# Attention of a vision-transformer kernel: order of scores, weights and values re-pipelined

**Profile.** One profiled execution on the slowest core, in us unless ns is written; L12 is line 12 of the kernel. 1 busy time (PEld: TensorE's weight loads), 2 busy tenths in 40 slices (PEclk: granted clock), 3 DMA queues, 4 the chain that ended last, 5 costly groups with the idle time before them and its releaser, 6 DMA issues. The chain is left out here.

```text
span 2833.1 us, 52941 instructions
## 1 busy us (share of the span) xinstructions
PE 2348.1 (83%) x15478; PEld 1515.8 (54%) x15478; DVE 2002.5 (71%) x3197; ACT 1471.9 (52%) x2410; POOL 1337.8 (47%) x994
## 2 busy tenths in 40 slices
PE   4889889889889874788998898899886388988886
PEld 2445556556556553444555565565555255555554
DVE  4873876876876863794578768777776377777776
ACT  3454555555656552355455565565554255555553
POOL 0341744744754663143347546546646244444442
PEclk9999999999999996998999999999998699999998
DMA  3000000000010013200000100100102423232320
GB/s 87 23 30 1 8 16 16 15 30 15 15 30 15 15 31 83 67 23 16 8 1 16 30 15 15 30 15 15 30 22 56 109 83 85 80 87 70 82 79 19
DMA packets 89508, 104.76 MB, mean 37 GB/s; under 512 B 30797, under 2 KB 66902, under 8 KB 89388
## 3 DMA queue, kind: packets, MB, share of 16 engines
q1 hardware_dynamic: 73836, 72.81, 9.1%
q0 software_dynamic: 13376, 30.34, 3.9%
q10 hardware_dynamic: 2176, 0.01, 0.0%
HBM read 62.28 MB, written 45.21 MB: 38 GB/s over the span
## 5 line engine op out<-in xcount | busy, mean ns | idle before, releaser
L929 POOL TENSOR_TENSOR arena<-arena 128x512 f32 (+1 forms) x512 | 798.5, 1595 | 172.4 <-ACT arena L1001 162.1
L667 PE MATMUL ps<-arena 128*128 (+5 forms) x2112 | 730.8, 346 | 68.4 <-DVE arena L1526 40.3
L668 PE MATMUL ps<-arena 128*128 (+5 forms) x2112 | 728.5, 345 | 0.0
L669 PE MATMUL ps<-arena 128*128 (+5 forms) x2112 | 726.9, 344 | 0.0
L1108 PE MATMUL ps<-arena 128*128 (+1 forms) x2048 | 576.7, 282 | 178.5 <-DVE arena L1012 177.0
L1012 DVE SCALAR_TENSOR_TENSOR arena<-arena 128x512 f16<-128x512 f16 (+1 forms) x512 | 477.1, 934 | 319.7 <-ACT arena L968 220.5
L1017 DVE TENSOR_TENSOR arena<-arena 128x512 f32<-128x512 f32 x512 | 535.0, 1045 | 62.3 <-ACT arena L976 53.1
L1109 PE MATMUL ps<-arena 128*128 (+1 forms) x2048 | 576.6, 282 | 0.0
L1110 PE MATMUL ps<-arena 128*128 (+1 forms) x2048 | 575.9, 281 | 0.0
L976 ACT ACTIVATE arena<-ps 128x512 f32 (+1 forms) x512 | 302.8, 591 | 404.4 <-DVE arena L1012 303.9
L968 ACT ACTIVATE arena<-arena 128x512 f16 (+1 forms) x512 | 322.6, 630 | 193.1 <-PE ps L1110 106.1
(11 more groups left out here) (231 smaller groups left out, 2523.5 us busy)
## 6 DMA issues: line engine op xcount, KB each, us to landing
arena<-in_L_ffn_w SPq DMA_DIRECT2D x18, 1024.0 KB, 11.4
token_rows<-arena SPq DMA_DIRECT2D x16, 1026.0 KB
arena<-in_xT SPq DMA_DIRECT2D x18, 512.0 KB, 4.6
residual_rows<-arena SPq DMA_DIRECT2D x16, 512.0 KB, 2.9
arena<-residual_rows SPq DMA_DIRECT2D x16, 512.0 KB, 4.4
out_tokens<-arena SPq DMA_DIRECT2D x16, 512.0 KB
arena<-token_rows,arena POOLq DMA_INDIRECT x88, 4.0
out_tokens<-arena POOLq DMA_INDIRECT x88, 2.6
```

The lines of the kernel that those rows point to most:

```text
L667: nc.tensor.matmul(out, x_hi, y_hi, start=start and i == 0, stop=False)
L668: nc.tensor.matmul(out, x_hi, y_lo, start=False, stop=False)
L669: last = nc.tensor.matmul(out, x_lo, y_hi, start=False, stop=stop and i == len(parts) - 1)
L929: pool.tensor_tensor(x, x, g.m[:], ALU.subtract).then_inc(s.sub, 1)
```

**Starting point.**

| what | value |
|---|---|
| time, median of 3 runs (range) | 2834.77 us (2833.23 to 2836.54) |
| span of the profiled execution | 2833.1 us (its own time is this span) |
| TensorE busy | 2348.1 us (83%) |
| VectorE busy | 2002.5 us (71%) |
| ScalarE busy | 1471.9 us (52%) |
| GpSimd busy | 1337.8 us (47%) |
| mean granted TensorE clock from 290 to 955 us | 0.96 |

**Reference program.**

```python
# x: (2, 64, 64, 256); one class token and 4096 image tokens of width 256 per image
h = linear(depthwise_conv3x3(batchnorm(x)))            # tokenizer
h = concat([cls_tok, h])                               # N = 4097 rows
z = layernorm(h)
Q, K, V = z @ Wq + bq, z @ Wk + bk, z @ Wv + bv        # one head of 256
h = h + softmax(Q @ K.T / sqrt(256)) @ V
z = layernorm(h)
idx = argmax(softmax(z @ gate_w + gate_b))             # 8 experts, capacity 1.25 T / 8
h = h + prob * (relu(z @ w1[idx] + b1[idx]) @ w2[idx] + b2[idx])   # 0 where over capacity
```

**Change tried.** Queries no longer stay in SBUF: the tokenizer stores each block of them to DRAM, and the attention loads one block at a time. The room goes to eight weight buffers in place of three. The order of TensorE runs scores 3 to 8 tiles ahead of the values and makes the first two tiles of the next block behind the last values. The maximum stays in its own PSUM bank (6), so scores alternate between two banks, 4 and 5; VectorE takes the running maximum from PSUM and also does the subtraction. The factor 2^14 goes into the shift, so the low half is a plain subtraction, done by GpSimd. VectorE's steps for the finished block are spread over the tiles, and the loops over tiles are written out.

```diff
@@ tokenizer: ScalarE writes the high half of the queries to q_out, GpSimd the low half, SyncE stores them
+            def store_queries(i, k):
+                sp.wait_ge(s.p_lo, i * 6 + 4)
+                sp.dma_start(g.queries[i], g.q_out[:, k].rearrange("p h c q -> p (h c q)"))\
+                    .then_inc(s.q_out[k], 16)
@@ attention, SyncE
+            def queries(j):
+                wait(sp, s.qk, j * NT)
+                wait(sp, s.ck_made, j)
+                settle(g, sp)
+                sp.dma_start(g.q[:].rearrange("p c q -> p (c q)"), g.queries[j]).then_inc(s.q_in, 16)
@@ GpSimd
-            def subtract(j, t):
-                x = g.panel[:, t]
-                pool.tensor_tensor(x, x, g.m[:], ALU.subtract).then_inc(s.sub, 1)
+            def low(j, t):
+                pool.wait_ge(s.p_hi2, (j - 1) * NT + t + 1)
+                k = t % AHEAD
+                pool.tensor_tensor(g.pl[:, k], g.panel[:, t], g.ph[:, k], ALU.subtract).then_inc(s.p_lo2, 1)
@@ ScalarE
+            def weight(j, t):
+                act.wait_ge(s.sub, (j - 1) * NT + t + 1)
+                x = g.panel[:, t]
+                nc.scalar.activation(x, x, ACT.Exp, scale=g.score[:]).then_inc(s.p_exp, 1)
+            def high(j, t):
+                i = (j - 1) * NT + t
+                wait(act, s.pv, i - (AHEAD - 1))
+                act.wait_ge(s.p_exp, i + 1)
+                nc.scalar.activation(g.ph[:, t % AHEAD], g.panel[:, t], ACT.Copy).then_inc(s.p_hi2, 1)
+            def keep(j, t):
+                wait(act, s.p_lo2, (j - 1) * NT + t + 1)
                 act.wait_ge(s.qk, j * NT + t + 1)
+                nc.scalar.activation(g.panel[:, t], ps[:, 4 + t % 2], ACT.Copy).then_inc(s.kept, 1)
@@ ScalarE, order of a block
+                for t in range(NT + 2 if scores or values else 0):
+                    if values and t < NT:
+                        weight(j, t)
+                    if values and 1 <= t <= NT:
+                        high(j, t - 1)
+                    if scores and t >= 2:
+                        keep(j, t - 2)
@@ VectorE
-            def low(j, t, k):
-                dve.wait_ge(s.p_hi2, (j - 1) * NT + t + 1)
-                nc.vector.scalar_tensor_tensor(out=g.pl[:, k], in0=g.panel[:, t], scalar=P_SCALE, in1=g.ph[:, k],
-                                               op0=ALU.mult, op1=ALU.subtract).then_inc(s.p_lo2, 1)
+            def subtract(j, t):
+                i = (j - 1) * NT + t
+                if t == 0:
+                    dve.wait_ge(s.m_ps, j)
+                dve.wait_ge(s.kept, i + 1)
+                x = g.panel[:, t]
+                nc.vector.tensor_tensor(x, x, ps[:, MAXBANK], ALU.subtract).then_inc(s.sub, 1)
             def largest(j, t):
+                if t:
+                    dve.wait_ge(s.maxed, j * NT + t)
                 dve.wait_ge(s.kept, j * NT + t + 1)
-                nc.vector.tensor_tensor(g.r[:], g.r[:], g.panel[:, t], ALU.max)
-                dve.drain().then_inc(s.maxed, 1)
+                if t == 0:
+                    nc.vector.tensor_copy(g.r[:], ps[:, 4]).then_inc(s.maxed, 1)
+                else:
+                    nc.vector.tensor_tensor(g.r[:], ps[:, 4 + t % 2], g.r[:], ALU.max).then_inc(s.maxed, 1)
@@ VectorE, order of a block
+                for t in range(3 if values else 0):
+                    subtract(j, t)
...
+                for t in range(NT):
                     if scores:
                         largest(j, t)
+                    if values and t + 3 < NT:
+                        subtract(j, t + 3)
...
+                        epilogue(n, t)        # expert choice ends at t == 27, slots at t == 29
@@ TensorE
+            def score(j, t):
+                if t == 0:
+                    pe.wait_ge(s.q_in, j * 16 + 16)
+                wait(pe, s.maxed, j * NT + t - 1)
...
+            def value(j, t):
+                first, last, k = t == 0, t == NT - 1, t % AHEAD
+                pe.wait_ge(s.p_lo2, (j - 1) * NT + t + 1)
...
+                for t in range(NT):
+                    if n is not None:
+                        epilogue(j, n, t, scores)      # t == 21: waits for the expert choice
+                    if values:
+                        value(j, t)
+                    if values and scores:
+                        for made in range(made, min(NT, t + 3 + min(5, t // 2))):
+                            score(j, made)
+                        made = min(NT, t + 3 + min(5, t // 2))
+                        if t == 25:
+                            turn_largest(j, n)
+                        if t == 28:
+                            spread_largest(j)
+                if more:
+                    score(j + 1, 0)
+                    score(j + 1, 1)
```

More of the change, by code:

```diff
@@ L14 @@
+import math
 import concourse.bass as bass
@@ L37 @@
 UPPER = 3
+AHEAD = 8
+MAXBANK = 6
 PW = IMG + 2
@@ L155, in _ @@
             nc.vector.tensor_scalar(g.score[:], g.score[:], float(D) ** -0.5, None, ALU.mult)
+            dve.drain()
+            nc.vector.reciprocal(g.shift[:], g.score[:])
+            dve.drain()
+            nc.vector.tensor_scalar(g.shift[:], g.shift[:], math.log(P_SCALE), None, ALU.mult)
             for i in range(2):
@@ L261, in _ @@
                 load(r * 2 + 1, 1)
-            with sp.Fori(0, NQB) as i:
-                store(i)
+            def store_queries(i, k):
+                sp.wait_ge(s.p_lo, i * 6 + 4)
+                sp.dma_start(g.queries[i], g.q_out[:, k].rearrange("p h c q -> p (h c q)"))\
+                    .then_inc(s.q_out[k], 16)
+            store(0)
+            store(1)
+            store_queries(0, 0)
+            with sp.Fori(1, NQB // 2) as r:
+                store(r * 2)
+                store_queries(r * 2 - 1, 1)
+                store(r * 2 + 1)
+                store_queries(r * 2, 0)
+            store_queries(NQB - 1, 1)
             sp.wait_ge(s.h_out, 16 * NQB)
+            for k in range(2):
+                sp.wait_ge(s.q_out[k], 8 * NQB + 16)
         @block.scalar
@@ L347, in one @@
                 if "d" in stages:
-                    low(i - 2)
+                    low(i - 2, k)
             pool.sem_inc(s.p_lo, 2)
@@ L697, in ep_evacuate, with ep_class_value, ep_stats, ep_variance @@
         nc.vector.scalar_tensor_tensor(out=g.row[0:np_, t, D:2 * D], in0=g.ps[0:np_, t, 0:D],
[L698 to L711, removed]
+                                       scalar=g.rs[0:np_, t:t + 1], in1=hb[0:np_, t], op0=ALU.mult, op1=ALU.add)\
+            .then_inc(s.freed, 1)
+def ep_class_value(nc, g, s, dve, n, t, np_, nt):
+    if t < nt and np_ == P:
+        if t == 0:
+            dve.drain()
+        nc.vector.scalar_tensor_tensor(out=g.row[:, t, D:2 * D], in0=g.c_v[:], scalar=g.ck_c[:, t:t + 1],
+                                       in1=g.row[:, t, D:2 * D], op0=ALU.mult, op1=ALU.add)
+    if t == SUB - 1:
+        dve.drain().then_inc(s.o, 1)
+def ep_stats(nc, g, s, dve, n, t, np_, nt):
+    if t < nt:
+        nc.vector.bn_stats(g.st[0:np_, t], g.row[0:np_, t, D:2 * D])
+def ep_variance(nc, g, s, dve, n, np_, nt):
+    dve.drain()
+    for t in range(nt):
+        nc.vector.bn_aggr(g.mv[0:np_, t], g.st[0:np_, t])
+    dve.drain()
+    nc.vector.tensor_scalar(g.var[0:np_, 0:nt], g.mv[0:np_, 0:nt, 1], EPS, None, ALU.add)
     dve.drain().then_inc(s.var2, 1)
@@ L717, in ep_pool_root, with ep_norm @@
     pool.tensor_tensor(g.rstd[0:np_, 0:nt], g.var[0:np_, 0:nt], g.expo[0:np_, 0:nt], ALU.pow).then_inc(s.rstd2, 1)
-def ep_norm(nc, g, s, dve, n, np_, nt):
-    dve.wait_ge(s.rstd2, n + 1)
-    for t in range(nt):
+def ep_norm(nc, g, s, dve, n, t, np_, nt):
+    if t == 0:
+        dve.wait_ge(s.rstd2, n + 1)
+    if t < nt:
         nc.vector.tensor_scalar(g.row[0:np_, t, 0:D], g.row[0:np_, t, D:2 * D], g.mv[0:np_, t, 0:1],
                                 g.rstd[0:np_, t:t + 1], ALU.subtract, ALU.mult)
-    dve.drain().then_inc(s.z, 1)
+    if t == SUB - 1:
+        dve.drain().then_inc(s.z, 1)
 def ep_turn(nc, g, s, pe, n, c, np_, nt):
@@ L770, in ep_route, with ep_share @@
     dve.drain()
-    v.tensor_tensor(l, l, wide(m), ALU.subtract)
+    v.tensor_tensor(l, l, m.unsqueeze(2).to_broadcast((np_, nt, E)), ALU.subtract)
     dve.drain().then_inc(s.l_sub, 1)
+def ep_share(nc, g, s, dve, n, np_, nt):
+    v = nc.vector
+    e, key = (x[0:np_, 0:nt] for x in (g.r_e, g.r_k))
+    m, d = (x[0:np_, 0:nt] for x in (g.r_m, g.r_d))
     dve.wait_ge(s.l_exp, n + 1)
@@ L851, in attention, with size @@
     ps = g.ps
[L853 to L870, removed]
+    def size(n):
+        return (1, 1) if isinstance(n, int) and n == 0 else (P, SUB)
     def rounds(engine, one):
@@ L876, in rounds @@
         one(1, True, True, 0)
-        with engine.Fori(2, NQB) as j:
+        with engine.Fori(2, NQB - 1) as j:
             one(j, True, True, j - 1)
+        one(NQB - 1, True, True, NQB - 2)
         one(NQB, False, True, NQB - 1)
         one(NQB + 1, False, False, NQB)
-    def size(n):
```

(265 more changed lines are left out.)

110 lines of the change are left out of this document (41 added, 69 removed).

**After the run.** New time over old: 1.0385, so slower.

| what | before | after |
|---|---|---|
| time, median | 2835.43 us | 2945.06 us |
| ratio to before (95% interval) | | 1.0385 (1.037 to 1.0399) |
| span of the profiled execution | 2833.1 us | 2941.9 us |
| TensorE busy | 2348.1 us | 2358.2 us |
| VectorE busy | 2002.5 us | 1620.1 us |

What follows compares the result with a forecast made beforehand. The prediction took TensorE to bound the attention: 2834.8 - 104 (waiting) + 14 (scores-only blocks) - 10 (values-only blocks) + 12 (clock) = 2747 us, range 2700 to 2805.

Steps and rivals of the forecast that it cites:

- TensorE bounds the attention: In the attention before the change, TensorE is busy for most of the 103.8 us a block and sets the pace.
- covering TensorE's wait for the low half: Values and scores laid over the block-end chain, less new waits, save about 6.5 us a block, 104 us for 16 blocks.
- Most of TensorE's 11 us of waiting a block for the low half should go: Before a tile's first value matmul, TensorE loses 178.5 us over 16 blocks, about 11 us each; most should go.
- TensorE should wait 3 us a block for the expert choice at tile 21: At tile 21 the choice stands in VectorE's order behind the maximum of tile 27; estimated cost 3 us a block.
- The blocks that make only scores should lose 7 us each to two banks: In two scores-only blocks, two banks are held through copy and maximum (0.6 + 0.7 us): 7 us lost each, 14 us.
- The blocks that make only values should gain 5 us each: Two values-only blocks are freed of GpSimd's 1.6 us a tile, its low half taking about 1.1 us: 5 us each.
- A denser TensorE might be granted less clock, 12 us: Over the whole sum, a denser TensorE may get less clock, so 12 us of the gain is taken off.
- The way to a slower kernel: VectorE's two 1.05 us passes plus finished-block steps fall behind two score banks: 2 us more a block, 2870 us; slower 0.09.

**Why the prediction was wrong.**

It forecast 2747 us, faster; measured were 2945 us, 3.9% slower than before. The step that failed is the first one, "TensorE bounds the attention": it was kept for the kernel after, so that covering TensorE's wait for the low half had to shorten each block, by 6.5 us, 104 us in all. In its place the blocks that make both scores and values went from 103.8 us to 113.4 us in the first image and 113.0 us in the second, 132 us more over both.

The main cause of the outcome is a ring between VectorE and ScalarE that the new orders of instructions make: the copy of score tile t to the panel on ScalarE releases the running maximum of t; behind it VectorE subtracts from tile t+3; that releases the exponential of t+3 on ScalarE, behind which stand the rounding of t+2 and the copy of t+1, which releases the next maximum. Started one behind the other they take 3.08 us a tile, though VectorE's two passes are 1.4 us and ScalarE's three 1.9 us, and TensorE's own matmuls of a tile need 2.61 us. One number shows it: with the subtraction four tiles ahead in place of three, and nothing else touched, the same kernel took 2664.7 us, 280 us less and 6% faster than before. Lengthening one link agrees: with the maximum read from SBUF (1.20 us in place of 0.69) the turn grew from 3.08 to 3.59 us and the kernel took 3117.6 us, although the same edit freed the score banks earlier.

The other steps, one by one:

- Most of TensorE's 11 us of waiting a block for the low half should go. Right: its idle time before the value matmuls fell from 178.5 to 6.7 us. But the wait moved: 190.6 us before the scores, for the maximum.
- TensorE should wait 3 us a block for the expert choice at tile 21. Found where it was put, but twice as long: 6.0 us a block (84.4 us in 14 waits), where the kernel before had 1.0. With the subtraction four tiles ahead it was 39.9 us in 14, 2.9 us each, so half of it came with the ring. It also costs clock: after the pause the next 2.7 us run at a granted 0.50. Taking up that step at tile 23 saved 78 us with the ring and 67 us without, about 5 us a block.
- The blocks that make only scores should lose 7 us each to two banks. About 5 us in the first image: the first maximum was spread at 295.7 us, and at 291.0 us with the bank freed by the copy.
- The blocks that make only values should gain 5 us each. Too small: from the matmul that spreads the last maximum of an image to its last value matmul the kernel before took 72.5 and 72.4 us, the kernel after 56.9 us both times. Some 6 us of the 16 are the block's start (1016.3 to 1022.5 us before), which the prediction counts elsewhere.
- A denser TensorE might be granted less clock, 12 us; no row stood behind this term, and no run shows it. The kernel after did not make TensorE denser: from 350 to 950 us it was busy for 500.5 us, against 531.5 before, at 0.97 against 0.96. Where it was denser the clock was not lower: 0.97 in the same window with the subtraction four tiles ahead (579.1 us busy), and 1.00 with the choice at tile 23 besides, busy for 99.7% of 500 us. The lowest, 0.92, came with the slow maximum, where it was busy for 467.2 of 600 us.
- The way to a slower kernel was seen in VectorE falling behind two score banks with passes of 1.05 us. The right engine and the wrong reason: the passes took 0.69 and 0.68 us, with one operand of each in PSUM, and VectorE was busy 382 us less than before; it idled in the ring. The same two banks did not keep the kernel from 2664.7 us.

Without the ring the sum would have erred the other way, 2664.7 us measured against 2747. One reason is the clock again. With the subtraction four tiles ahead and the choice at tile 23 a block took 88.3 us, 15.5 us less than before, though TensorE had idled for only 11 to 12 us of a block. The remaining 4 us are busy time: by the window of the kernel before from the first spread on (first line below) TensorE is busy for about 92 us of its 103.8 us a block, at 0.96, and with both edits it was busy for 498.38 of 500 us, 88 us a block, at 1.00. The second group of lines shows the pause at the expert choice in the kernel after, the matmuls behind it and those after them (window, its length, TensorE's busy time, granted clock, DMA share, GB/s):

```profile
290.00:955.00 665.00, 589.61 (x3987) 0.96 0.06 18
```

```profile
836.50:842.30 5.80, 0.00 (x0) 0.73 0.00 0
843.10:845.80 2.70, 2.70 (x22) 0.50 0.92 274
846.00:850.00 4.00, 4.00 (x26) 1.00 0.24 67
```

Of the two levels, 0.50 is 1.2 GHz and 1.00 is 2.4 GHz. The value matmuls of the 2.7 us window start every 0.215 us in place of 0.109. The Trainium skill, "TensorE: Matmul & The Clock Gate", section "Loop structure matters more than you think", says that whether matmuls stay warm is set by the loop nest, and its bad example is a long wait for a DMA between matmuls that leaves the clock at half; these rows agree, with 6.0 us of waiting for VectorE in place of a DMA.

**What to carry to other kernels.**

When two in-order engines release each other, do not stop at each engine's busy time per tile: follow one tile through both orders and write down which tile each instruction works on, then divide the length of the closed path by the number of tiles that it advances. Here the path advanced one tile in 3.08 us, with each engine idle for 1.35 us of it or more; one tile more of lead was worth 280 us. An idle time that repeats in every turn on both engines (1.35 and 1.47 us here), each naming the other as releaser, is how such a ring looks in a timeline.

**What the runs showed of the hardware.**

In the kernel whose running maximum is read from the panel in SBUF, the time of that VectorE instruction (128x512 in fp32, both inputs in SBUF) went with what GpSimd did. In the first block, where GpSimd was mostly idle, it took 0.69 us; over the whole kernel its median was 1.20 us and its mean 1.07 us. With one operand in PSUM it took 0.69 us each time, beside a working GpSimd too. In the lines, the durations are least, median and greatest in ns: both in SBUF, first block; both in SBUF, whole kernel; one in PSUM, whole kernel.

```profile
L1074 DVE TENSOR_TENSOR arena<-arena x31: 692/693/694, 236.5 to 287.5; 128x512 f32<-128x512 f32 x31
L1074 DVE TENSOR_TENSOR arena<-arena x496: 683/1198/1625, 236.5 to 2405.5; 128x512 f32<-128x512 f32 x166
L1074 DVE TENSOR_TENSOR arena<-ps,arena x496: 691/692/694, 236.5 to 2230.8; 128x512 f32<-128x512 f32 x166
```

In the steady turn GpSimd's low half, which reads and writes SBUF, overlaps the maximum in both kernels: it starts 0.43 us before a maximum of 1.20 us at 640.21 us, and 0.44 us before one of 0.69 us at 796.42 us. First with both in SBUF, then with one in PSUM:

```profile
639.78 1.09 POOL L981 TENSOR_TENSOR arena<-arena 128x512 f16<-128x512 f32 x1 [3.29 <-ACT arena L1022]
```

```profile
795.98 1.09 POOL L981 TENSOR_TENSOR arena<-arena 128x512 f16<-128x512 f32 x1 [1.99 <-ACT arena L1022]
```

The group, with the maximum read from the panel:

```profile
L1074 DVE TENSOR_TENSOR arena<-arena 128x512 f32<-128x512 f32 x496 | 530.3, 1069 | 791.9 <-ACT arena L1028 789.1
```

The Trainium skill, "SBUF — State Buffer", section "Who interferes with whom", says that a VectorE instruction with at most one SBUF input, outside the two-port modes, does not contend with GpSimd; the 0.69 us with one operand in PSUM beside the low half agree. So reading the maximum from PSUM makes that pass shorter where GpSimd works beside it; what it is worth in a kernel without the ring was not tried.
